# Cross-attention with expert layer: the softmax sum split between POOL and DVE

**Trace summary.** How to read it: one execution, slowest core, us unless ns; L and a number is a source line. 1 busy time by engine, 2 the same in 40 slices (tenths; PEclk the granted TensorE clock), 3 DMA queues, 4 the chain that set the end, 5 groups by cost and what they waited for, 6 DMA issues and landing times.

```text
span 90.6 us, 1884 instructions
## 1 busy us (share of the span) xinstructions
PE 69.2 (76%) x534; PEld 56.8 (63%) x535; DVE 57.5 (63%) x193; ACT 46.3 (51%) x102; POOL 43.8 (48%) x57
## 2 busy tenths in 40 slices
PE   4999254999999288879492699999979599997000
PEld 1394043798888177734140599999969499996000
DVE  0029979675999959199970346867861878876100
ACT  0613585505555058948020678997691798632000
POOL 6006204422440444202037877787778778767720
PEclk9999995559999999999999859999999999999855
DMA  2999999940000000015001122120000000100000
GB/s 24 315 262 401 410 434 448 398 174 0 0 0 4 0 0 7 0 50 167 24 0 30 34 51 39 36 62 15 19 28 25 26 29 18 48 19 13 1 0 0
DMA packets 4664, 8.18 MB, mean 90 GB/s; under 512 B 906, under 2 KB 3732, under 8 KB 4400
## 3 DMA queue, kind: packets, MB, share of 16 engines
q1 hardware_dynamic: 3120, 6.53, 19.5%
q0 software_dynamic: 960, 1.07, 4.7%
q10 hardware_dynamic: 576, 0.48, 2.0%
HBM read 7.48 MB, written 1.52 MB: 99 GB/s over the span
## 4 chain that ended last, share of the span: by engine, by line
PE 31%; DVE 23%; issue 18%; POOL 9%; ACT 6%; DVEq 4%; DMA 3%; ACTq 2%; POOLq 0%
PE ps L790 9%; PE ps L798 7%; POOL pn L229 6%; PE ps L698 4%; PE ps L645 4%; PE ps L686 3%; DMA zl<-token_rows,idx 3%; DVE sh L432 2%; DVE nm L429 2%; POOL out L259 2%; DVE hs L598 2%; DVEq L630 2%; ACT pt L310 2%; DVE row_oh L467 2%; DVE st L406 2%
## 5 line engine op out<-in xcount | busy, mean ns | idle before, releaser
L251 POOL DMA_INDIRECT zl<-token_rows,idx x15 | 15.5, 1033 | 9.2 <-DVE idx L570 4.9
L790 PE MATMUL ps<-zts,w1c 128*128 128x128 f32 x120 | 17.6, 294 | 0.9 <-DVE zts L590 0.9
L259 POOL DMA_INDIRECT out<-fin,idx x15 | 15.0, 1001 | 5.1 <-issue 4.1
L790 PEld LDWEIGHTS ps<-zts,w1c 128*128 128x128 f32 x120 | 16.1, 208 | 1.2 <-DVE zts L590 1.2
L229 POOL TENSOR_TENSOR pn<-pr,rden 128x512 f32<-128x512 f32 x8 | 8.4, 1049 | 17.3 <-DVE rden L438 16.1
L798 PE MATMUL ps<-w2s,hts 128*128 x120 | 15.9, 277 | 0.6 <-ACT hts L362 0.6
L798 PEld LDWEIGHTS ps<-w2s,hts 128*128 128x128 f32 x120 | 14.5, 192 | 0.9 <-issue 0.9
L598 DVE TENSOR_TENSOR hs<-ps,pbs 128x512 f32<-128x512 f32 x15 | 10.2, 682 | 4.7 <-PE ps L790 4.7
L349 ACT COPY w1c<-w1s 128x512 f32 x15 | 9.2, 613 | 7.1 <-issue 3.7
L645 PE MATMUL ps<-filler 128*128 128x512 bf16 x40 | 11.0, 428 | 1.3 <-POOL filler L213 1.3
L362 ACT ACTIVATE hts<-hs 128x512 f32<-128x512 f32 x15 | 9.3, 623 | 4.9 <-DVE hs L598 3.6
(11 more groups left out here) (121 smaller groups left out, 94.3 us busy)
## 6 DMA issues: line engine op xcount, KB each, us to landing
w1s<-in_w SPq DMA_DIRECT2D x1, 2048.0 KB, 11.6
w2s<-in_w SPq DMA_DIRECT2D x1, 2048.0 KB, 15.8
xts<-in_xt SPq DMA_DIRECT2D x2, 256.0 KB, 4.6
xs<-in_x SPq DMA_DIRECT2D x2, 256.0 KB, 5.2
b2b<-in_b SPq DMA_DIRECT2D x1, 512.0 KB, 6.9
token_rows<-pay SPq DMA_DIRECT2D x1, 393.0 KB, 3.9
zl<-token_rows,idx POOLq DMA_INDIRECT x15, 2.5
out<-fin,idx POOLq DMA_INDIRECT x15, 2.2
```

What stands on the lines that cost most here:

```text
L251: nc.gpsimd.indirect_dma_start(out=zl[:, n % LANES, :], out_offset=None, in_=rows, in_offset=bass.IndirectOffsetOnAxis(ap=idx[:, n:n + 1], ...
L259: nc.gpsimd.indirect_dma_start(out=out_rows, out_offset=bass.IndirectOffsetOnAxis(ap=idx[:, n:n + 1], axis=0), in_=fin[:, n, :], in_offset ...
L790: last = mm(ps[:, par, c * P:(c + 1) * P], w1c[:, par, c * P:(c + 1) * P], zts[:, par, :], start=True, stop=True)
```

**Starting point.**

- time, median of 3 (lowest to highest): 93.81 us (92.46 to 94.17)
- the profiled execution: its time, its span: 92.42 us, 90.6 us
- busy in the span: PE, DVE, ACT, POOL: 76%, 63%, 51%, 48%
- attention loop, 14.48 us to 38.5 us of the span: transposes of tiles 0 to 7 start at 15.59, 19.80, 22.46, 24.77, 27.13, 31.33, 33.70, 36.00 us
- busy from 20.4 to 26.98 us (6.58 us): PE, DVE, ACT, POOL: 6.58, 5.45, 3.62, 2.63 us
- DVE, each tile: sum of the exponents, reciprocal, maximum, shift: 0.67, 0.25, 0.69, 0.69 us
- granted TensorE clock, 14.0 to 20.4 us, and after: 0.50, then 0.99 to 1.00

**Computes.**

```python
# x: (2, 512, 128), ctx: (2, 32, 128), 16 heads of 8
def xattn(x, context):
    q, k, v = heads(x @ Wq.T), heads(context @ Wk.T), heads(context @ Wv.T)
    scores = einsum('bhqd,bhkd->bhqk', q, k) * SCALE
    scores = where(tril(ones((t, kv_t), bool)), scores, -inf)
    probs = softmax(scores, axis=-1)             # over 32 keys of each head
    return merge(einsum('bhqk,bhkd->bhqd', probs, v)) @ Wo.T + bo
x = x + xattn(layernorm(x), ctx)
# each token then goes through the one of 8 experts that its features choose:
# y = xs + relu(h @ W1[e].T + b1[e]) @ W2[e].T + b2[e];  out = alpha*y + (1-alpha)*feats
x = x + expert_layer(layernorm(x))
```

**Modification.** After the exponents of a tile, POOL adds keys 16 to 31 of each head to keys 0 to 15, into a new tile `halves` of two buffers; DVE sums the 256 columns of that instead of the 512 of `pr`. On POOL the fold of tile n+1 stands ahead of the multiplication of tile n.

```diff
--- before.py
+++ after.py
@@ -101,6 +101,7 @@
         nm = sb("nm", [P, NT, H])
         sh = sb("sh", [P, 3, H, KV])
         pr = sb("pr", [P, 3, H, KV])
+        halves = sb("halves", [P, 2, H, KV // 2])
         den = sb("den", [P, NT, H])
         rden = sb("rden", [P, NT, H])
         pn = sb("pn", [P, 2, H, KV])
@@ -165,7 +166,7 @@
         s_cent, s_cents, s_woc, s_wocs, s_vwp, s_vw, s_xb = sems("s_cent s_cents s_woc s_wocs s_vwp s_vw s_xb")
         s_ve, s_sd, s_rs = sems("s_ve s_sd s_rs")
 
-        s_s, s_sub, s_exp, s_rden, s_pn, s_t, s_pt, s_y = sems("s_s s_sub s_exp s_rden s_pn s_t s_pt s_y")
+        s_s, s_sub, s_exp, s_half, s_rden, s_pn, s_t, s_pt, s_y = sems("s_s s_sub s_exp s_half s_rden s_pn s_t s_pt s_y")
 
         s_oh, s_u2, s_sd2, s_nmr, s_paya, s_za, s_zd, s_rank, s_row_oh, s_tile_oh, s_ids, s_idx, s_etab, s_written = sems(
             "s_oh s_u2 s_sd2 s_nmr s_paya s_za s_zd s_rank s_row_oh s_tile_oh s_ids s_idx s_etab s_written")
@@ -222,7 +223,17 @@
                 nc.gpsimd.tensor_tensor(xtb[:, b * T:(b + 1) * T], xts[:, b * T:(b + 1) * T],
                                         pbs[:, PB["bo"]:PB["bo"] + 1].to_broadcast([P, T]), ALU.add).then_inc(s_xb, 1)
 
+            def fold(n):
+                pool.wait_ge(s_exp, n + 1)
+                if n >= 2:
+                    pool.wait_ge(s_rden, n - 1)
+                nc.gpsimd.tensor_tensor(halves[:, n % 2, :, :], pr[:, n % 3, :, 0:KV // 2], pr[:, n % 3, :, KV // 2:],
+                                        ALU.add).then_inc(s_half, 1)
+
+            fold(0)
             for n in range(NT):
+                if n + 1 < NT:
+                    fold(n + 1)
                 pool.wait_ge(s_rden, n + 1)
                 if n >= 2:
                     pool.wait_ge(s_t, n - 1)
@@ -433,8 +444,8 @@
                                         nmn.unsqueeze(3).to_broadcast([P, C, HC, KV]), ALU.add).then_inc(s_sub, 1)
 
             def norms(n):
-                dve.wait_ge(s_exp, n + 1)
-                link(nc.vector.tensor_reduce(den[:, n, :], pr[:, n % 3, :, :], X, ALU.add))
+                dve.wait_ge(s_half, n + 1)
+                link(nc.vector.tensor_reduce(den[:, n, :], halves[:, n % 2, :, :], X, ALU.add))
                 nc.vector.reciprocal(rden[:, n, :], den[:, n, :]).then_inc(s_rden, 1)
 
             spread_kv()
```

**Outcome.** The kernel now needs 8.6% more time.

| | before | changed |
|---|---|---|
| time, median (lowest to highest) | 93.13 us (92.02 to 94.17) | 100.94 us (99.91 to 103.47) |
| profiled execution: time, span | 92.42 us, 90.6 us | 99.91 us, 98.1 us |
| granted TensorE clock, mean | 0.914 | 0.912 |
| DVE, sum of one tile | 0.67 us | 0.42 us |
| POOL busy | 43.8 us | 49.3 us |

The changed kernel is slower: ratio 1.0859, 95% interval 1.0786 to 1.0932. The ratio leaves disturbed executions out; the medians are over all.

The account below looks back on a forecast made before the run. The prediction took a ring through TensorE, ACT and POOL, 3.7 us a tile, to bound the attention loop. Start 1.1 us plus loop 4.6 us made 5.7 us more: 99.2 us, range 97.0 to 101.0.

Parts of the forecast that it names:

- The ring as predicted: Attention loop: transposes, copy, exponents, fold, scaling, next transposes close a loop through TensorE, ACT and POOL; 3.7 us a turn.
- The rival that the longer way from the exponents to the reciprocal makes the loss: Ahead of the reciprocal: the added POOL-to-DVE hop delays scaling; with DVE's whole sum, spacing 2.3 us, 93 to 95 us.
- That the fold's length alone makes it: POOL, attention loop: the fold's length costs the time; nearly without it, spacing 2.3 to 2.5 us, 93 to 95 us.
- DVE's saving worth nothing: Attention loop: about 0.26 us off DVE's 0.67 us sum gains nothing by itself, except at tiles 4 to 5.
- The start: Tile 0's scaling waits for tile 1's exponents and fold, starting near 15.6 us instead of 14.48 us: 1.1 us later.
- The sum: Whole kernel: 1.1 us at the start plus 4.6 us in the loop, 5.7 us more; nothing behind the loop changes.
- Tile 6 to tile 7: End of the attention loop: tile 7's transposes follow tile 6's after 2.3 us.
- another clock dip: One of the allowances in the range 97.0 to 101.0 us, beside fold length and scatter; no size of its own.
- From tile 0 to tile 6: Attention loop: tile 1's transposes near 20.9 us instead of 19.80, then five rings to tile 6, 18.5 us.

**Why the prediction named the cause and came out too low.**

**The main cause of the slowdown is POOL's order.** The fold (POOL's addition of one half of the keys to the other) of tile n+1 stands ahead of the scaling of tile n. It waits for the exponents of n+1, which ACT makes only after the copy of tile n-1's transposes, and these need the scaling of n-1. The chain through three engines closes on itself, a ring, and takes 3.77 us for each tile, where the tiles lay 2.31 us apart. With the scaling put ahead of the next tile's fold, and all the rest of the change kept, the kernel took 93.37 us against 93.28 us before (ratio 1.0068, interval 0.9993 to 1.0143), against 100.94 us as changed.

**The ring as predicted: right.** The prediction built it from transposes to the end of the exponents (1.89 us), a fold (0.63 us), a scaling (1.05 us) and handing over (0.15 us), 3.7 us in all; the trace has 3.77 us, four times over. The fold was sized too short by 0.10 us (it took 0.73 us), and the handing over too long by 0.05 us. The rival that the longer way from the exponents to the reciprocal makes the loss was tested by giving DVE its whole sum back, the folds left in place unread: the spacing stayed at 3.77 us. That the fold's length alone makes it was tested by a fold of 16 columns, 0.24 us long: the spacing was still 3.27 us, 0.96 us above the 2.31 us before. With the small fold's own 0.24 us taken off, the wait makes about 0.72 us of the extra 1.46 us (an estimate) and the fold's 0.73 us make the other half.

**DVE's saving worth nothing: right.** Its sum fell from 0.67 to 0.42 us for each tile, and in the ring DVE is busy for 2.06 of 3.77 us. In the kernel with the scaling first, where the ring is cut, the saving didn't show either: POOL then waits 0.82 us between each fold and its scaling, a loop of 2.56 us.

**The start: right in mechanism and nearly in size.** Tile 0's scaling had to wait for tile 1's exponents and fold. The prediction gave this 1.1 us; from tile 0's exponents to its transposes it was 4.60 us, before 3.38 us, so 1.22 us. A second trace of the changed kernel, of an execution of 101.31 us, has 5.15 us there, so the size varies from one execution to the next.

**The sum: too small, by TensorE's clock above all.** Start and loop were put at 5.7 us more; in the profiled executions (99.91 and 92.42 us) they are 7.95 us more, 2.25 us above. Three terms make that up:

- Tile 6 to tile 7 was put at 2.3 us, as before. It took 3.61 us, at a granted clock of 0.53: +1.3 us. Before, the clock was 1.00 there. This is the step that failed most: the prediction took the matmuls at the clock of the kernel before, although its own ring leaves TensorE idle for a third of each turn. With unused matmuls in these gaps the clock stayed at 1.00 and tile 7 followed 2.36 us later, with the ring unchanged. So the half clock follows from the ring's idle time, as far as these few traces can show it (there in all three with the ring of 3.77 us and its gaps left empty, absent in both with the gaps filled), and it is not a cause of the ring. The prediction's range did name another clock dip, but its upper end lay only 1.8 us above the point, which had to hold the dip of 1.3 us, a longer fold and the scatter together.
- From tile 0 to tile 6 the prediction implies 4.2 + 5 x 3.7 = 22.7 us; it was 23.5 us, +0.8 us. Of that, 0.5 us is the ring from tile 1 to 2, which took 4.23 us at a mean clock of 0.73 as the early stretch at half clock reached into it (3.78 us at 1.00 in the second trace of the changed kernel); the other four were 0.07 us longer each than assumed.
- The start was 0.1 us longer.

In the profiled execution 0.5 us came back ahead of the loop, by scatter, and behind it nothing changed (54.63 us, before 54.60 us), as the prediction said. That execution was the fastest of four. In the second trace the half clock lasted beyond tile 7's transposes (0.83 over the next 3.8 us), and the part behind them took 55.3 us, 0.7 us more than before. In the times the forecast was 99.2 us from 93.81 us, 5.7% more, and 8.6% was measured. (93.81 + 5.7 is 99.5 us; 99.2 us is what the 5.7 us make on the mean of the three times before, 93.48 us.) How much of the typical time the second stretch at half clock costs is not settled: timed side by side, the changed kernel took 101.06 us and the one with unused matmuls 99.73 us, with ratios to the kernel before of 1.0757 (1.0655 to 1.0859) and 1.0699 (1.0619 to 1.0779), which overlap.

The Trainium skill, page "TensorE: Matmul & The Clock Gate", section "What's actually happening", puts it so: "the default state is throttled, and activity releases the throttle." The traces agree between tile 6's transposes and tile 7's: 0.53 and 0.50 with TensorE's gaps left empty, 1.00 with them filled.

**What to carry to other kernels.**

Before work for tile n+1 is put ahead of work for tile n on an in-order engine, write down what the new work waits for and follow that back through the orders of the other engines: if it leads to this engine's own last result, the chain is the new time for each tile, and no engine needs to be full for it. The length of such a ring can be summed from rows of the kernel before, and here that came within 0.07 us. Then look again at TensorE: a ring that leaves it idle can cost its clock too (here 1.3 us where tile 7 follows tile 6), and a sum that takes every matmul at its old clock comes out too low.

**What was not expected of the hardware.**

- POOL's addition of two full inputs costs more for each column than its multiplication by a repeated one: it took 0.73 us for 256 columns and 0.24 us for 16, so 2.0 ns a column ((732 - 245) / 240); the multiplication of 512 columns by a repeated reciprocal took 1.05 us, 1.6 ns a column from the same base ((1047 - 245) / 496), both estimates. Half the columns was therefore 0.70 of the time, not 0.60. The operation isn't the reason: in the kernel before, POOL's addition of one repeated value to 512 columns (`xtb`) took 1.03 us, as long as the multiplication. Whether the second full input or the fold's reading of 16 columns out of every 32 costs the difference isn't shown.
- The Trainium skill, page "GPSIMD Engine Reference", section 3.1, has 4497 ns for an addition of two inputs of 2048 columns, which makes an estimate of 2.2 ns a column with its fixed cost in it. The fold's 2.0 ns a column lies near it, and the scaling's 1.6 ns below.
- The granted clock fell to half around tile 6's transposes in both traces of the changed kernel, and in that with the whole sum given back to DVE and the folds kept, after rings in which TensorE had been busy for 2.1 to 2.5 of 3.77 us, and the four transposes of a tile went from 0.66 to between 1.10 and 1.12 us; with the fold of 16 columns, at 2.1 to 2.5 of 3.27 us, it did not fall in the one trace taken.
